# Halves of K and Q exchanged by ScalarE copies instead of DMAs, and a projection's four products summed in one VectorE chain

### What does this kernel compute?

```
# x: (2, 512, 512); HIDDEN 512, NH 32, NKV 8, HD 128, GS 128
def _dequant(codes, scales):                       # one scale for every 128 rows of a column
    return (codes - 8.0) * repeat(scales, GS, axis=0)

def _rope(x):                                      # even and odd channels are rotated together
    xe, xo = x[..., ::2], x[..., 1::2]
    re, ro = xe * cos - xo * sin, xo * cos + xe * sin
    return stack([re, ro], axis=-1).reshape(x.shape)

h = layernorm(x)
q, k, v = (h @ _dequant(codes, scales) for each of q, k, v)   # 32 heads of q, 8 of k and v
q, k = _rope(q), _rope(k)
attn = softmax(q k^T / sqrt(128) + causal mask)    # 4 heads of q share one of k and v
x = x + (attn v) @ _dequant(o_codes, o_scales)
h = layernorm(x)                                   # no weights; RMS norm with ln_w follows in the block
x = x + (silu(rms(h) @ gate_w^T) * (rms(h) @ up_w^T)) @ down_w^T
```

### What does the change do?

- The two DMAs of each exchange become two ScalarE copies of 64 x 512 between partition halves (`swap` moves from the SyncE list to the ScalarE list).
- ScalarE scales only product 0 of each of K, Q and V. VectorE scales products 1, 2 and 3 and adds each to the running sum in `part`; the last writes `acc`. The additions of pairs (`add_pairs`) fall away on both engines.
- `part` has 6 buffers of 128 x 512 and `pair` (4 buffers, beside 2 of `part`) is gone.
- TensorE waits for a product bank's reader in the new assignment.
- The lists of steps of all five engines are in another order; of the SyncE list both versions are shown.

```diff
-SM_BUFS, PAIR_BUFS, UNIT_BUFS = 3, 4, 3
+SM_BUFS, SUM_BUFS, UNIT_BUFS = 3, 6, 3
 
 FIRST_BANKS = PJ_BANKS + PT_BANKS
 
 POOL_TILES = (2,)
+SWAPS = 2
+
+CHAINED = (K, Q, V,)
+
+
+def runs_of(w):
+
+    return [(0, 1, 2, 3)] if w in CHAINED else [(0, 1), (2, 3)]
+
+
+def is_scaled(w, kb):
+    return kb in [run[0] for run in runs_of(w)]
+
+
+def is_last(w, kb):
+    return w in CHAINED and kb == KB - 1
+
+
+PRODUCTS = [(g, w, kb) for g in range(NKV) for w in (K, Q, V) for kb in range(KB)]
+RUNS = [(g, w, run) for g in range(NKV) for w in (K, Q, V) for run in runs_of(w)]
+RUN_AT = {(g, w, kb): r for r, (g, w, run) in enumerate(RUNS) for kb in run}
+SCALED_UP_TO = [sum(is_scaled(w, kb) for g, w, kb in PRODUCTS[:i + 1]) for i in range(len(PRODUCTS))]
+SUMMED_UP_TO = [sum(not is_scaled(w, kb) and not is_last(w, kb) for g, w, kb in PRODUCTS[:i + 1])
+                for i in range(len(PRODUCTS))]
...
 SP_STEPS = in_order("""
-    load.K@2 load.V@1 load.Q@1 load_own@0 load.K@4 load.K@3 swap.K@0 load.V@2 load.Q@2 swap.Q@0 load.Q@3 swap.K@1
-    load.V@4 load.V@3 swap.Q@1 load.O@0 load.V@5 swap.K@2 load.K@5 load.Q@4 swap.Q@2 load.O@1 swap.K@3 load_ffn@3
-    swap.Q@3 load.Q@5 load.O@2 load.K@6 swap.K@4 swap.Q@4 load.Q@6 load.O@3 swap.K@5 load.K@7 load.V@7 swap.Q@5
-    load.V@6 load.Q@7 load.O@4 swap.Q@6 swap.K@6 load_ffn@2 load.O@5 swap.K@7 swap.Q@7 load.O@6 load.O@7 load_ffn@4
-    load_ffn@1""")
+    load.Q@1 load.Q@2 load.K@2 load.K@3 load.V@1 load.Q@3 load.V@3 load.K@5 load.V@2 load_own@0 load.K@4 load.O@0
+    load.Q@4 load.V@4 load.O@1 load.V@5 load.Q@5 load_ffn@4 load.Q@6 load.O@2 load_ffn@2 load.K@7 load.V@7 load.V@6
+    load.K@6 load.O@3 load_ffn@1 load.O@4 load.Q@7 load_ffn@3 load.O@5 load.O@6 load.O@7""")
...
-            part = early("part", [P, 2, S])
-            pair = early("pair", [P, PAIR_BUFS, S])
+            part = early("part", [P, SUM_BUFS, S])
...
-        def add_pairs(eng, ops, g, w):
-            u = 3 * g + w
-            eng.wait_ge(pj_paired, 2 * u + 2)
-
+        def run_free(eng, r):
+
+            if r >= SUM_BUFS:
+                g, w, _ = RUNS[r - SUM_BUFS]
+                eng.wait_ge(acc_set[w], g + 1)
+
+        def acc_free(eng, g, w):
             if w == V:
                 after(eng, v_turned, g)
             else:
-                after(eng, swap_done[w], 32 * g)
+                after(eng, swap_done[w], SWAPS * g)
                 after(eng, cos_set[w], g)
-            ops.tensor_tensor(acc[:, w], pair[:, 2 * u % PAIR_BUFS], pair[:, (2 * u + 1) % PAIR_BUFS],
+
+        def add_pairs(eng, ops, g, w):
+            first, second = RUN_AT[g, w, 0], RUN_AT[g, w, 2]
+            eng.wait_ge(pj_summed, SUMMED_UP_TO[product(g, w, KB - 1)])
+            acc_free(eng, g, w)
+            ops.tensor_tensor(acc[:, w], part[:, first % SUM_BUFS], part[:, second % SUM_BUFS],
                               ALU.add).then_inc(acc_set[w], 1)
 
 
         def sine(eng, ops, g, w):
             eng.wait_ge(rope_in, 32)
-            eng.wait_ge(swap_done[w], 32 * (g + 1))
+            eng.wait_ge(swap_done[w], SWAPS * (g + 1))
...
-            def swap(g, w):
-                sp.wait_ge(acc_set[w], g + 1)
-
-                after(sp, rope_set[w], g)
-                sp.dma_start(swapped[0:HALF, w], acc[HALF:HD, w]).then_inc(swap_done[w], 16)
-                sp.dma_start(swapped[HALF:HD, w], acc[0:HALF, w]).then_inc(swap_done[w], 16)
-
...
                 act.wait_ge(pj_done, i + 1)
-
-                after(act, pj_paired, i // 2 - 1)
-                src, dst = product_bank(i), part[:, i // 2 % 2]
+                r = RUN_AT[g, w, kb]
+                run_free(act, r)
+                src, dst = product_bank(i), part[:, r % SUM_BUFS]
...
+            def swap(g, w):
+                act.wait_ge(acc_set[w], g + 1)
+
+                after(act, rope_set[w], g)
+                for to, of in ((slice(0, HALF), slice(HALF, HD)), (slice(HALF, HD), slice(0, HALF))):
+                    nc.scalar.activation(swapped[to, w], acc[of, w], ACT.Copy).then_inc(swap_done[w], 1)
...
-            def paired(g, w, kb):
+            def summed(g, w, kb):
 
                 i = product(g, w, kb)
-                m = i // 2
+                r = RUN_AT[g, w, kb]
                 dve.wait_ge(pj_done, i + 1)
-                dve.wait_ge(pj_scaled, m + 1)
-
-                u = (m - PAIR_BUFS) // 2
-                after(dve, acc_set[u % 3], u // 3 + 1)
-                src, even, dst = product_bank(i), part[:, m % 2], pair[:, m % PAIR_BUFS]
+                dve.wait_ge(pj_scaled, SCALED_UP_TO[i])
+                if not is_scaled(w, kb - 1):
+                    dve.wait_ge(pj_summed, SUMMED_UP_TO[i - 1])
+                src, so_far = product_bank(i), part[:, r % SUM_BUFS]
+                dst = so_far
+                if is_last(w, kb):
+                    acc_free(dve, g, w)
+                    dst = acc[:, w]
                 if w == Q:
                     for h in range(HPG):
                         by = q_sc[:, kb, HPG * g + h:HPG * g + h + 1]
                         last = nc.vector.scalar_tensor_tensor(out=head_of(dst, h), in0=head_of(src[:], h), scalar=by,
-                                                              in1=head_of(even, h), op0=ALU.mult, op1=ALU.add)
+                                                              in1=head_of(so_far, h), op0=ALU.mult, op1=ALU.add)
                 else:
                     by = (k_sc if w == K else v_sc)[:, kb, g:g + 1]
-                    last = nc.vector.scalar_tensor_tensor(out=dst, in0=src[:], scalar=by, in1=even, op0=ALU.mult,
+                    last = nc.vector.scalar_tensor_tensor(out=dst, in0=src[:], scalar=by, in1=so_far, op0=ALU.mult,
                                                           op1=ALU.add)
-                last.then_inc(pj_paired, 1)
+                last.then_inc(acc_set[w] if is_last(w, kb) else pj_summed, 1)
...
-                    pe.wait_ge(pj_paired if before % 2 else pj_scaled, before // 2 + 1)
+                    was_g, was_w, was_kb = PRODUCTS[before]
+                    if is_scaled(was_w, was_kb):
+                        pe.wait_ge(pj_scaled, SCALED_UP_TO[before])
+                    elif is_last(was_w, was_kb):
+                        pe.wait_ge(acc_set[was_w], was_g + 1)
+                    else:
+                        pe.wait_ge(pj_summed, SUMMED_UP_TO[before])
```

More of the change, by code:

```diff
@@ L73 @@
-POOL_STEPS = in_order("""
[L74 to L82, removed]
@@ L83 @@
-ACT_STEPS = in_order("""
[L84 to L99, removed]
@@ L100 @@
-DVE_STEPS = in_order("""
[L101 to L121, removed]
@@ new lines @@
+    load.Q@1 load.Q@2 load.K@2 load.K@3 load.V@1 load.Q@3 load.V@3 load.K@5 load.V@2 load_own@0 load.K@4 load.O@0
+    load.Q@4 load.V@4 load.O@1 load.V@5 load.Q@5 load_ffn@4 load.Q@6 load.O@2 load_ffn@2 load.K@7 load.V@7 load.V@6
+    load.K@6 load.O@3 load_ffn@1 load.O@4 load.Q@7 load_ffn@3 load.O@5 load.O@6 load.O@7""")
+POOL_STEPS = in_order("""
+    convert.K@1 convert.Q@1 cosine.K@0 cosine.Q@0 sine.K@0 convert.Q@2 convert.K@2 convert.K@3 rope_sum.K@0 cosine.K@1
+    sine.K@1 rope_sum.K@1 cosine.Q@1 convert.Q@3 normed.1@0 normed.0@0 cosine.K@2 sine.K@2 normed.2@0 convert.K@4
+    normed.3@0 cosine.Q@2 normed.1@1 normed.0@1 rope_sum.K@2 convert.K@5 normed.2@1 convert.Q@4 normed.3@1 normed.0@2
+    cosine.Q@3 sine.K@3 normed.1@2 cosine.K@3 normed.2@2 rope_sum.K@3 normed.3@2 sine.K@4 convert.Q@5 convert.Q@6
+    cosine.K@4 cosine.Q@4 normed.0@3 rope_sum.K@4 normed.1@3 normed.2@3 cosine.K@5 convert.K@6 normed.3@3 convert.K@7
+    sine.K@5 normed.0@4 rope_sum.K@5 cosine.Q@5 normed.2@4 normed.1@4 normed.3@4 sine.K@6 cosine.K@6 cosine.Q@6
+    normed.0@5 convert.Q@7 rope_sum.K@6 normed.2@5 normed.1@5 normed.3@5 cosine.K@7 normed.0@6 sine.K@7 cosine.Q@7
+    rope_sum.K@7 normed.2@6 normed.1@6 normed.3@6 normed.0@7 normed.1@7 normed.2@7 normed.3@7""")
@@ new lines @@
+ACT_STEPS = in_order("""
+    scaled.K0@0 scaled.Q0@0 swap.K@0 scaled.V0@0 swap.Q@0 scaled.K0@1 convert.V@1 scaled.Q0@1 swap.K@1 scaled.V0@1
+    exp.0@0 copy_v@0 exp.1@0 swap.Q@1 scaled.K0@2 exp.2@0 scaled.Q0@2 copy_pt.0@0 convert.V@2 swap.K@2 convert.V@3
+    copy_pt.1@0 exp.3@0 scaled.V0@2 swap.Q@2 copy_pt.2@0 exp.0@1 exp.1@1 copy_pt.3@0 exp.2@1 scaled.K0@3 copy_o.1@0
+    copy_v@1 convert.V@4 scaled.Q0@3 copy_pt.0@1 copy_pt.1@1 exp.3@1 copy_pt.2@1 exp.0@2 swap.K@3 scaled.V0@3 exp.1@2
+    copy_pt.3@1 exp.2@2 swap.Q@3 scaled.K0@4 copy_v@2 copy_pt.0@2 exp.3@2 copy_o.1@1 scaled.Q0@4 copy_pt.1@2 swap.K@4
+    copy_pt.2@2 scaled.V0@4 exp.0@3 swap.Q@4 exp.1@3 convert.V@5 scaled.K0@5 copy_pt.3@2 copy_v@3 exp.2@3 scaled.Q0@5
+    convert.V@6 copy_pt.0@3 copy_pt.1@3 copy_pt.2@3 exp.3@3 scaled.V0@5 swap.Q@5 copy_o.1@2 swap.K@5 exp.0@4
+    scaled.K0@6 copy_pt.3@3 exp.1@4 exp.2@4 scaled.Q0@6 convert.V@7 copy_v@4 exp.3@4 copy_pt.0@4 copy_o.1@3 swap.K@6
+    scaled.V0@6 copy_pt.1@4 copy_pt.2@4 exp.0@5 scaled.K0@7 copy_pt.3@4 exp.1@5 swap.Q@6 exp.2@5 copy_v@5 copy_pt.0@5
```

(44 more changed lines are left out.)

40 lines of the change are left out of this document (18 added, 22 removed).

### Where does the old version spend its time?

One profiled execution on the slowest core, in us unless ns is written; L12 is line 12 of the kernel. 1 busy time (PEld: TensorE's weight loads), 2 busy tenths in 40 slices (PEclk: granted clock), 3 DMA queues, 4 the chain that ended last, 5 costly groups with the idle time before them and its releaser, 6 DMA issues. The chain is left out here.

```text
span 199.6 us, 2963 instructions; the slowest of 8 cores (192.0 to 199.6 us)
## 1 busy us (share of the span) xinstructions
PE 165.6 (83%) x860; PEld 100.1 (50%) x860; DVE 151.5 (76%) x317; ACT 104.5 (52%) x250; POOL 107.8 (54%) x97
## 2 busy tenths in 40 slices
...
GB/s 128 258 301 337 162 212 305 250 94 273 306 293 340 158 294 338 383 256 259 298 197 283 378 96 206 335 375 236 251 271 267 311 369 385 190 0 3 0 0 53
DMA packets 11072, 47.15 MB, mean 236 GB/s; under 512 B 1456, under 2 KB 1840, under 8 KB 7088
## 3 DMA queue, kind: packets, MB, share of 16 engines
...
## 5 line engine op out<-in xcount | busy, mean ns | idle before, releaser
L410 POOL TENSOR_SCALAR probs<-probs,recips 128x128 f32<-128x128 f32 (+3 forms) x32 | 28.5, 897 | 15.4 <-DVE recips L691 15.1
L831 PE MATMUL bank<-xt_hi,codes 128*128 128x512 f16 x64 | 25.9, 405 | 12.1 <-DVE pair L670 5.6
L564 ACT ACTIVATE part<-bank,scales_sb 128x512 f32<-128x512 f32 x32 | 21.9, 684 | 25.9 <-PE bank L831 25.6
L375 POOL TENSOR_SCALAR codes<-codes_in 128x512 f16<-128x512 int32 (+1 forms) x17 | 22.5, 1323 | 19.7 <-DMA codes_in<-qkv_codes 15.2
L879 PE MATMUL bank<-o_weights,o_sb 128*128 128x512 f32 x64 | 30.7, 594 | 0.0
L699 DVE SCALAR_TENSOR_TENSOR o_weights<-codes_in,o_scales_sb 128x512 f32<-128x512 int32 x32 | 26.9, 856 | 4.0 <-issue 3.3
L674 DVE SCALAR_TENSOR_TENSOR pair<-bank,scales_sb,part 128x512 f32<-128x512 f32 x32 | 23.8, 743 | 5.7 <-PE bank L831 5.2
L831 PE MATMUL bank<-xt_lo,codes 128*128 128x512 f16 x64 | 25.9, 405 | 0.0
L571 ACT ACTIVATE probs<-probs,lowest 128x128 f32<-128x128 f32 (+3 forms) x32 | 17.9, 563 | 10.9 <-DVE lowest L684 10.8
L840 PE MATMUL bank<-roped 128*128 128x128 f32 (+3 forms) x64 | 21.9, 450 | 0.0
L561 ACT ACTIVATE part<-bank,scales_sb 128x128 f32<-128x128 f32 x64 | 18.2, 375 | 5.9 <-PE bank L827 5.8
...
## 6 DMA issues: line engine op xcount, KB each, us to landing
...
swapped<-acc SPq DMA_DIRECT2D x32, 128.0 KB, 3.9
...
```

Of the source, the lines that this page charges most:

```text
L375: last = ops.tensor_scalar(dst, src, -8.0, 1.0, ALU.add, ALU.mult)
L410: last = ops.tensor_scalar(p, p, by, 1.0, ALU.mult, ALU.mult)
L564: last = nc.scalar.activation(dst, src[:], ACT.Identity, scale=by)
L831: last = nc.tensor.matmul(dst[:], wk[:, kb], xx[:, kb], start=xx is xt_hi, stop=xx is xt_lo)
```

### What were the times without the change?

| what | value |
|---|---|
| median of 3 runs | 202.9 us (201.55 to 205.01) |
| the profiled execution's own time | 201.4 us |
| its span on the slowest core (core 0) | 199.6 us |
| spans of the 8 cores | 192.0 to 199.6 us |
| TensorE busy (matmuls) | 165.6 us, 83% of the span |
| VectorE busy | 151.5 us, 76% |
| GpSimd busy | 107.8 us, 54% |
| ScalarE busy | 104.5 us, 52% |
| moved by DMA | 47.15 MB, mean 236 GB/s |

### What was predicted before the run?

The attention loop decides, with TensorE near its limit but not always fed (13.7 us idle). Of that idle 8 us go and 3 us return as waits for VectorE: 202.9 - 5 = 197.9 us, range 191 to 207.

### Faster or slower?

The kernel now needs 3.5% less time.

The changed kernel took 195.95 us (median of 4 runs, 194.28 to 196.52), the kernel before 203.47 us (4 runs, 201.55 to 205.01). The ratio is 0.9647, with a 95% interval from 0.9542 to 0.9752: 7.5 us or 3.5% faster. Predicted were 197.9 us and a range of 191 to 207. In some executions of any of these kernels the cores of one die run longer at a lower granted clock; a ratio leaves these out, and where too few others were left, medians are given side by side.

The account below looks back on a forecast made before the run.

Parts of the forecast that it names:

- Faster by about 5 us, 197.9: Whole kernel: 8 us of TensorE's attention-loop idle go, 3 us return as waits, net 5 from 202.9 us.
- Shorter rotations as two copies replace an exchange of 3.9 us: Attention loop: 32 DMAs of 3.9 us go, two copies take about 1.2 us; shares the 8 us with earlier codes.
- Codes arrive earlier as the queue no longer waits for sums: Load queue: waits for sums of 21.0 + 11.0 us go; shares the 8 us of TensorE idle with shorter rotations.
- VectorE gets 9.4 us more, of which 3 come back as waits: Attention loop: 1.17 us more per group, 117.2 us of VectorE work; 3 us show as TensorE waits.
- ScalarE is not the limit: Attention loop: ScalarE loses half its scaled products, gains four half-height copies per group, each at most about 0.595 us.
- The strongest rival, 209 us by the chain on VectorE: Attention loop: all 9.4 us land on the path, about 3 us of waits saved; slower by over 2% had 0.24.

### Why was the prediction right, and which steps of it were not?

The main cause of the 7.5 us: the exchange of halves left the DMA engines and the queue of the loads, so rotations no longer wait for transfers that land late among the loads, and no load stands behind an exchange. Before, an exchange DMA landed after 2.3 us with no load in flight, 4.8 with two and 9.3 with four. VectorE and GpSimd waited 8 to 9 us for landings on the four slowest cores and 1 to 2 us on the two fastest, and on the four slowest alone GpSimd waited 2.5 to 3.0 us more, at about 80 us, for codes issued right behind an exchange. The slowest core's attention ended at 160.7 us, the fastest's at 153.1. With copies it ends at 151.7 to 153.8 on all eight, and no DMA is left in the chain of work that ends last.

In the kernel before, with copies of an eighth of the width (the rest of the exchange left out) and all sums and orders as they were, the slowest of cores 4 to 7 came down from between 199.0 and 201.6 us to between 194.8 and 196.7. With only the exchange put back on DMAs in the changed kernel, issued from ScalarE's queue at the places of the copies, it took 252.1 us; that is far more than 7.5 us, as its order of steps leaves an exchange little time. The chain on VectorE is what makes whole copies affordable: they put 20 us on ScalarE, and the chain takes about 20 off (its busy time is 104.5 before, 104.6 after). Copies alone took 206.6 us, the chain alone 213.6, and the changed kernel without the chain 215.4; neither part was a gain without the other. These runs put a part into an order of steps made without it, and what that order costs, or gains, was not separated.

Point by point:

- **Faster by about 5 us, 197.9.** Right in direction, 2.5 us too little. The sum was 8 us less idle time of TensorE and 3 us of new waits for VectorE, net 5. From 24 us to the end of attention, TensorE idled 13.8 us on the slowest core before and 9.0 on the slowest after: 4.7 went. That the net came so near is partly luck, as the 3 us that were to come back did not.
- **Shorter rotations as two copies replace an exchange of 3.9 us.** This step held: two copies take 1.26 us (about 1.2 was estimated), and VectorE's wait for an exchange fell from 6.7 us on the slowest core to 0.3. What the prediction did not see is why the idle time was there: it took the median of 3.9 us on one core as the price, and the loss lay in the late landings on some cores. The spans were 192.0 to 199.6 us before and 190.4 to 192.4 after; the fastest core gained 1.6 us, the slowest 7.2.
- **Codes arrive earlier as the queue no longer waits for sums.** This step held in part. GpSimd's waits for codes add up to 15.1 us before and 14.8 after, but most of that is ahead of the loop. Inside it, the four slowest cores waited 2.5 to 3.0 us for one load of codes (12.2 us from issue to landing on core 0, in the chain that ended last), and after the change none did. The queue lost 32 us of waits for sums and, which the prediction left out, 34.4 us in which an exchange waited for the rotation before. Most of this freed time bought little: the queue now waits 45.9 + 31.3 + 26.1 = 103 us for buffers to come free, where it waited 11.5 + 7.6 + 5.0 = 24 before. Moving the exchange back within the changed kernel, to ScalarE's queue or to SyncE's, took 252.1 and 255.6 us: there the place in the queue is worth little beside the exchange itself.
- **VectorE gets 9.4 us more, of which 3 come back as waits.** Both terms were off. The sums took 7.8 us more. The forecast priced 32 more multiply-adds of Q at 0.338 us each, 10.8 us, but they overlap: 64 of them kept VectorE busy for 17.8 us before, not 21.6, and 96 for 27.0 after. The waits failed in sign: TensorE's weight loads waited 22.5 us for VectorE to free a bank before and 12.7 after. VectorE as a whole got only 1.9 us more, since other instructions became shorter. The weighing of the output weights went from 27.3 to 23.1 us, the sine product of Q from 8.2 to 6.6. In the trace of core 0 before, one weighing takes 684 ns while GpSimd does nothing and 945 ns beside a busy GpSimd, and GpSimd's busy time fell from 107.8 to 89.0 us. The Trainium skill, "SBUF — State Buffer", section "Who interferes with whom", states that a VectorE instruction with two inputs in SBUF contends with a GpSimd instruction that reads SBUF; the trace agrees in part, with these 684 and 945 ns, but over all cores the median was 1090 ns beside GpSimd's additions of K, which the change takes away, and only 691 beside its scaling of softmax, which reads SBUF too. How much of the time this is worth was not tried by itself.
- **ScalarE is not the limit.** True only as long as both parts come together. A share of 52% does not show that TensorE's product banks wait for it once it has more to do: with each copy made twice, 20 us more of ScalarE work, the changed kernel took 209.6 us, 13.6 more, and TensorE waited 9.6 us for scaled products instead of 1.8. In the kernel before, with its sums in pairs, whole copies took 206.6 us and copies of an eighth of the width 201.3 and attention ended 5 us sooner (narrow copies are also 0.7 us sooner done; the copies made twice rule that out as the whole reason). So ScalarE's time, not the sums' new place, decides whether the copies pay.
- **The strongest rival, 209 us by the chain on VectorE.** It did not happen; VectorE's idle time, 25.2 us of the stretch from 24 to 157 us before and 18.4 after, and its shorter other work took the chain in. With the chain alone, in the order of before and with the exchange still on DMAs, the time was 213.6 us beside 203.9, a larger loss than the rival's.
